# Graph network and mixture of experts on one core: where VectorE loads its bin registers

## The chip, the cores and the metric

The kernel runs on one core of a Trainium2 chip. The metric is the device time of one execution in microseconds (us); of the kernel before there are three runs. One further execution was profiled, and all rows of the trace come from it. TensorE multiplies matrices, VectorE and ScalarE work on rows of up to 128 partitions, GpSimd computes slowly but also writes the descriptors of indirect transfers, SyncE only issues transfers. Each engine has a sequencer that reads the program in order, does register work itself and hands the engine's instructions on.

## What is computed

There are 6250 nodes of 256 features and 100000 edges, sorted by destination, with one weight each. After a layer norm of the nodes, each edge gives a message:

```
x   = concat(h[dst], h[src], weight)
msg = silu(x @ mW1 + mb1)
msg = layer_norm(msg, ln_g, ln_b)
msg = silu(msg @ mW2 + mb2)
agg = segment_sum(msg, dst, 6250)
h   = h + silu(concat(h, agg) @ uW1 + ub1) @ uW2 + ub2
```

Then follows a mixture of 8 experts with top-2 routing over all nodes. The change touches the messages alone.

## The kernel before, in words

`gnn_ffn` runs five stages one after the other: `nodes_and_sort` (node products and a sort of the edges into tiles of 128, each tile with destinations in one bin of 126 nodes), `messages`, `update`, `route` and `experts`. The change lies in `messages`.

In `messages` two tiles (256 edges) make a group; there are 419 groups. Every engine runs its own program, a software pipeline in which turn n handles different steps of different groups; `live(d)` says that group n - d exists. `pipeline` writes out 16 turns, then loops over turns and writes out the rest; on VectorE the loop's body holds 8 turns, on the other engines 16. Buffers form rings of RING = 8 groups, or of two. The order of the work on an engine is the order in which `step` writes it; semaphores join the engines.

Of a group g, in the order of its life:

- GpSimd, turn g: waits until the ring's buffer is free, then issues two indirect transfers (L1010) that gather 256 rows of 256 numbers from DRAM into `rows`. GpSimd writes their descriptors itself.
- VectorE, turn g: compares the tile's places with a ramp and gets `onehot` (L1176), and copies two further columns (L1180).
- TensorE transposes `onehot` (turn g), and multiplies it with the rows of the bin (turn g + 1) into `ps_pre`.
- VectorE, turn g + 1: waits for that product and, at L1213, for the landing of the gathered rows; adds the two (L1215). ScalarE applies silu (L1070).
- VectorE, turn g + 2: statistics (L1189), gathered into mean and variance (L1207), after which GpSimd adds the epsilon (L1017, "the scaling" below) and takes the power -0.5 (L1020, "the power").
- VectorE, turn g + 4: the shift of the norm (L1167, two small instructions). ScalarE normalises with it (L1043), TensorE transposes the rows.
- ScalarE and VectorE split the result into two parts (t_hi L1065, t_lo L1199, VectorE in turn g + 5, with a wait set up at L1198); TensorE multiplies with mW2; ScalarE applies silu (L1049); TensorE, turn g + 6, multiplies the messages with `onehot` into `ps_agg`.
- VectorE, turn g + 7: adds the two halves of `ps_agg` to the row of the tile's bin in `node_rows` (L1159, `add_sums`, once for each tile). Which bin that is stands in the table `tile_bin` in SBUF, and VectorE has to load it into a register: `value_load` at L1183, one for each tile, which becomes register operations, a load and an assertion on the sequencer (the table of bins is complete before the stage begins).

So VectorE's turn n, as written, is: shift of group n - 4; comparison and copy of group n; the two register loads and the first sum of group n - 7; statistics of n - 2; second sum of n - 7; t_lo of n - 5; mean and variance of n - 2; the addition of the gathered rows of n - 1. GpSimd's turn n is: the two gathers of group n, then scaling and power of group n - 2.

Of the kernel before, what the change touches and what calls it, by code (L numbers as in the profile page):

```python
# [13 lines left out]
ds = bass.ds  # L14
# [10 lines left out]
BINS = -(-NODES // BIN)  # L25
# [891 lines left out]
def messages(nc, dram, node_rows, ident, kept):  # L917
# [6 lines left out]
    with ExitStack() as ctx:  # L924
        def sb(name, shape, dt=F32):
            return ctx.enter_context(nc.sbuf_tensor(name, shape, dt))
# [4 lines left out]
        tile_bin = sb("tile_bin", [1, TABLE_P * TABLE_C], I32)  # L931
# [47 lines left out]
        def pipeline(engine, step, last, turns=2):  # L979

            for n in range(2 * RING):
                step(n // RING, n % RING, lambda d: n - d >= 0)
            whole_turns = (GROUPS - 1) // (turns * RING) * turns
            with engine.Fori(2 // turns, whole_turns // turns) as j:
                for turn in range(turns):
                    for r in range(RING):
                        step(turns * j + turn if turns > 1 else j, r, lambda d: True)
            for n in range(whole_turns * RING, GROUPS + last):
                step(n // RING, n % RING, lambda d: n - d < GROUPS)

        @block.sync
        def _(sp):
            sp.dma_start(tile_bin[:], one_row(dram["tile_bins"])).then_inc(table_in, 16)
            sp.wait_ge(table_in, 16)
# [149 lines left out]
        @block.vector  # L1144
        def _(dve):
            nc.vector.memset(one[:], 1.0).then_inc(added, 1)
            dve.wait_ge(table_in, 16)

            def step(j, r, live):
                n = RING * j + r  # L1150
                b = {}

                def add_sums(i, d):
                    g = n - d
                    dve.wait_ge(part_ready, g + 1)

                    dve.wait_ge(added, 2 * g + i + 1)
                    sums = node_rows[0:BIN, ds(b[i], 1), :]
                    nc.vector.tensor_tensor(sums, sums, ps_agg[0:BIN, i * D:(i + 1) * D]  # L1159
                                            .rearrange("p (o f) -> p o f", o=1), ALU.add).then_inc(added, 1)  # L1160

                if live(4):

                    g, q = n - 4, (r - 4) % RING
                    dve.wait_ge(rstd_ready, g + 1)
                    for i in range(2):
                        sh = nc.vector.scalar_tensor_tensor(  # L1167
                            out=shift[:, q, i:i + 1], in0=mv[:, q, i, 0:1], scalar=rstd[:, q, i:i + 1], in1=one[:],
                            op0=ALU.mult, op1=ALU.subtract, reverse1=True)
                    sh.then_inc(shift_ready, 1)  # L1170
                if live(0):
                    if live(RING):

                        dve.wait_ge(part_ready, n - RING + 1)
                    tiles = slots[:, ds(2 * n, 2), :]
                    nc.vector.tensor_tensor(  # L1176
                        onehot[:, r, :, 0:BIN],
                        iota[:, 0:BIN].rearrange("p (o n) -> p o n", o=1).broadcast_to([P, 2, BIN]),
                        tiles[:, :, 1:2].broadcast_to([P, 2, BIN]), ALU.is_equal)
                    nc.vector.tensor_copy(onehot[:, r, :, BIN:P], tiles[:, :, 2:4]).then_inc(onehot_ready, 1)  # L1180
                if live(7):
                    for i in range(2):
                        b[i] = dve.value_load(tile_bin[0:1, ds(2 * (n - 7) + i, 1)], min_val=0, max_val=BINS - 1)  # L1183
                    add_sums(0, 7)
                if live(2):
                    g, q = n - 2, (r - 2) % RING
                    dve.wait_ge(silu_ready, g + 1)
                    for i in range(2):
                        nc.vector.bn_stats(st6[:, i, :], rows[q][:, i, :]).then_inc(tile_stats, 1)  # L1189
                if live(7):  # L1190
                    add_sums(1, 7)
                if live(5):

                    g, k = n - 5, (r - 5) % 2
                    dve.wait_ge(hi_ready, g + 1)
                    if live(2):

                        dve.wait_ge(tile_stats, 2 * (n - 2) + 2)  # L1198
                    nc.vector.tensor_tensor(t_lo[:, k].rearrange("p i c e -> p (i c e)"), ps_rt[k][:],  # L1199
                                            t_hi[:, k].rearrange("p i c e -> p (i c e)").bitcast(F32),  # L1200
                                            ALU.subtract).then_inc(lo_ready, 1)
                if live(2):
                    g, q = n - 2, (r - 2) % RING
                    if not live(5):
                        dve.wait_ge(tile_stats, 2 * g + 2)
                    for i in range(2):
                        ag = nc.vector.bn_aggr(mv[:, q, i, :], st6[:, i, :])  # L1207
                    ag.then_inc(stats_ready, 1)
                if live(1):
                    g, q = n - 1, (r - 1) % RING  # L1210
                    dve.wait_ge(a_gathered, g + 1)

                    dve.wait_ge(b_landed[q], 32 * (j + (r >= 1)))  # L1213
                    x = rows[q][:].rearrange("p i f -> p (i f)")
                    nc.vector.tensor_tensor(x, x, ps_pre[q % 2][:], ALU.add).then_inc(pre_ready, 1)  # L1215

            pipeline(dve, step, 7, turns=1)

def update(nc, t, dram, node_rows, ident, tokens_t, ps_logits, w):
# [613 lines left out]
```

## Time and profile before

| | us |
|---|---|
| median of 3 runs (2935.9 to 2941.3) | 2937.9 |
| the profiled execution, its own time | 2942.1 |
| its span, first to last instruction | 2940.0 |
| busy in the span: TensorE, VectorE, ScalarE, GpSimd | 2410.7, 2230.1, 1852.6, 1589.7 |

The engines are named PE (TensorE), DVE (VectorE), ACT (ScalarE), POOL (GpSimd) in the rows; a q behind the name marks the engine's sequencer. L12 is line 12 of the kernel before. "Idle before" is the time for which the engine stood still ahead of instructions of a group, with the releaser that the profile infers; "issue" stands where it sees no semaphore that ended the wait. Times in a time line are from the start of the span. The messages run from about 610 to 2150 us; the prediction reads the stretch from 700 to 2000 us, and turns within it.

### The profile page before, as it was taken

The page shows a single profiled execution, that of the slowest core. Times are in us where ns is not written, and L with a number is a line of the kernel's source. Part 1 is how long each engine was busy: PE and PEld are TensorE (multiplying, and loading weights), DVE is VectorE, ACT ScalarE, POOL GpSimd, SP SyncE. Part 2 cuts the span into 40 slices and gives each one's busy share as a digit, 9 for nine tenths or more (in the row PEclk, how much of TensorE's full clock was granted, in tenths as well). Part 3 has the DMA queues.
Part 4 walks back from the last instruction along what each step waited for, and adds up shares of the span by engine and source line. Part 5 has one row for each costly group of instructions (what it writes and reads, how often), then busy time and mean ns, then how long its engine had stood idle before and what let it go on. Part 6 is the DMA issues. An engine that isn't in the chain of part 4 may idle for free. (4 is left out here: it accounts for less than half of the span.)

```text
span 2940.0 us, 71060 instructions
## 1 busy us (share of the span) xinstructions
PE 2410.7 (82%) x17442; PEld 2252.2 (77%) x17443; DVE 2230.1 (76%) x6896; ACT 1852.6 (63%) x4148; POOL 1589.7 (54%) x2124
## 2 busy tenths in 40 slices
PE   0000990089999999999999999999979699999999
PEld 0000880079999999999999999999869599999999
DVE  9991670279999999999999999999846755555555
ACT  5430220168888888888888888888835555555554
POOL 0017777568788787887878878788725300000000
PEclk9999995589999999999999999999989899999999
DMA  4000450022222222222222222222343100000000
GB/s 147 0 2 9 128 147 9 12 87 73 71 74 72 71 71 71 73 72 71 73 71 72 73 71 72 71 73 71 68 122 93 27 11 11 11 11 11 11 11 14
DMA packets 110142, 169.39 MB, mean 58 GB/s; under 512 B 27419, under 2 KB 81821, under 8 KB 109960
## 3 DMA queue, kind: packets, MB, share of 16 engines
q0 software_dynamic: 48832, 112.23, 13.7%
q1 hardware_dynamic: 59156, 55.09, 6.2%
q10 hardware_dynamic: 2100, 1.45, 0.2%
q8 instruction: 23, 0.38, 0.1%
q14 instruction: 31, 0.25, 0.0%
HBM read 138.66 MB, written 29.79 MB: 57 GB/s over the span
## 5 line engine op out<-in xcount | busy, mean ns | idle before, releaser
L1010 POOL DMA_INDIRECT rows<-b_rows,dst_row x838 | 838.2, 1000 | 231.3 <-issue 144.8
L1137 PE MATMUL ps_z<-w_hi,t_hi 128*128 128x256 f32 x1676 | 547.1, 326 | 0.0
L1124 PE MATMUL ps_agg<-rows,onehot 128*126 128x256 f32 x1676 | 454.5, 394 | 17.8 <-DVE node_rows L1159 15.0
L1138 PE MATMUL ps_z<-w_lo,t_hi 128*128 128x256 f32 x1676 | 468.0, 279 | 0.0
L1139 PE MATMUL ps_z<-w_hi,t_lo 128*128 128x256 f32 x1676 | 467.7, 279 | 0.0
L1043 ACT ACTIVATE rows<-rows,shift,rstd_m 128x256 f32<-128x256 f32 x838 | 452.7, 588 | 0.2 <-DVE shift L1167 0.2
L1159 DVE TENSOR_TENSOR node_rows<-node_rows,ps_agg 126x256 f32 x838 | 345.5, 412 | 105.3 <-issue 88.1
L438 POOL DMA_INDIRECT sorted_edges<-pay,place x245 | 241.3, 985 | 279.0 <-DVE place L780 199.5
L1070 ACT ACTIVATE rows<-rows 128x512 f32<-128x512 f32 x419 | 265.1, 633 | 187.1 <-DVE rows L1215 182.3
L1124 PEld LDWEIGHTS ps_agg<-rows,onehot 128*126 128x126 f32 x1676 | 281.2, 187 | 73.4 <-DVE node_rows L1159 22.5
L1785 DVE TENSOR_TENSOR g_lo<-g,g_hi 128x504 fp32r<-128x504 f32 x200 | 136.8, 684 | 253.2 <-ACT g_hi L1703 253.2
L1020 POOL TENSOR_TENSOR rstd_m<-mv_m,half_m 128x2 f32<-128x2 f32 x419 | 307.8, 735 | 34.9
L1137 PEld LDWEIGHTS ps_z<-w_hi,t_hi 128*128 128x128 f32 x1676 | 315.8, 188 | 11.7
L1138 PEld LDWEIGHTS ps_z<-w_lo,t_hi 128*128 128x128 f32 x1676 | 315.7, 188 | 10.8
L1696 ACT ACTIVATE g<-ps_h,b 128x252 f32<-128x252 f32 x400 | 166.2, 466 | 242.0 <-PE ps_h L1731 242.0
L1139 PEld LDWEIGHTS ps_z<-w_hi,t_lo 128*128 128x128 f32 x1676 | 314.4, 188 | 0.0
L1189 DVE BATCH_NORM_STATS2 st_m<-rows 128x6 f32<-128x256 f32 x838 | 312.6, 415 | 1.8 <-ACT rows L1070 1.8
L1199 DVE TENSOR_TENSOR t_lo<-ps_rt,t_hi 128x512 fp32r<-128x512 f32 x419 | 286.6, 684 | 0.2
L1215 DVE TENSOR_TENSOR rows<-rows,ps_pre 128x512 f32<-128x512 f32 x419 | 275.3, 657 | 12.3 <-DMA rows<-b_rows,dst_row 12.2
L1065 ACT ACTIVATE t_hi<-ps_rt 128x512 fp32r<-128x512 f32 x419 | 250.2, 597 | 21.0 <-PE ps_rt L1113 2.3
L1113 PE MATMUL ps_rt<-ident,rows 128*128 128x128 f32 x1676 | 254.1, 274 | 4.4 <-ACT rows L1043 4.2
L1092 PE MATMUL ps_pre<-a_hi,onehot_t 128*128 x838 | 240.7, 309 | 9.2 <-issue 6.0
(274 smaller groups left out, 5997.3 us busy)
## 6 DMA issues: line engine op xcount, KB each, us to landing
rows<-b_rows,dst_row POOLq DMA_INDIRECT x838
b_rows<-b_out SPq DMA_DIRECT2D x50, 126.0 KB
u_rows<-u_out SPq DMA_DIRECT2D x50, 126.0 KB
xh_rows<-xh_out SPq DMA_DIRECT2D x50, 126.0 KB
u_row<-u_rows SPq DMA_DIRECT2D x50, 126.0 KB
xh_row<-xh_rows SPq DMA_DIRECT2D x50, 126.0 KB
node_rows<-in_x SPq DMA_DIRECT2D x1, 6174.0 KB
out_rows<-node_rows SPq DMA_DIRECT2D x49, 126.0 KB
```

The costliest lines, as they stand in the source:

```text
L1010: nc.gpsimd.indirect_dma_start(rows[r][:, i, :], None, dram["b_rows"], bass.IndirectOffsetOnAxis(ap=dst_row[:, r, i:i + 1], axis=0)).then_ ...
L1020: nc.gpsimd.tensor_tensor(rstd[:, q, :], mv[:, q, :, 1], half[:], ALU.pow).then_inc(rstd_ready, 1)
L1043: nm = nc.scalar.activation(rows[q][:, i, :], rows[q][:, i, :], ACT.Identity, bias=shift[:, q, i:i + 1], scale=rstd[:, q, i:i + 1])
L1070: nc.scalar.activation(x[:], x[:], ACT.Silu).then_inc(silu_ready, 1)
L1124: mm = pe.matmul(ps_agg[0:BIN, i * D:(i + 1) * D], onehot[:, q, i, 0:BIN], rows[q][:, i, :], start=True, stop=True)
L1137: pe.matmul(z, t_hi[:, k, i, c, :], w2_hi[:, c, :], start=(c == 0), stop=False)
L1138: pe.matmul(z, t_hi[:, k, i, c, :], w2_lo[:, c, :], start=False, stop=False)
L1139: mm = pe.matmul(z, t_lo[:, k, i, c, :], w2_hi[:, c, :], start=False, stop=(c == KC - 1))
L1159: nc.vector.tensor_tensor(sums, sums, ps_agg[0:BIN, i * D:(i + 1) * D] .rearrange("p (o f) -> p o f", o=1), ALU.add).then_inc(added, 1)
L1189: nc.vector.bn_stats(st6[:, i, :], rows[q][:, i, :]).then_inc(tile_stats, 1)
L1199: nc.vector.tensor_tensor(t_lo[:, k].rearrange("p i c e -> p (i c e)"), ps_rt[k][:], t_hi[:, k].rearrange("p i c e -> p (i c e)").bitcast( ...
L1215: nc.vector.tensor_tensor(x, x, ps_pre[q % 2][:], ALU.add).then_inc(pre_ready, 1)
```

## The change

In VectorE's turn the two register loads of the bins of group n - 7 move from right ahead of the first sum to the head of the turn, ahead of the shift of group n - 4. Behind them stand now the two instructions of the shift, the comparison and the copy, then the sum.

```diff
@@ -1159,6 +1159,9 @@
                     nc.vector.tensor_tensor(sums, sums, ps_agg[0:BIN, i * D:(i + 1) * D]
                                             .rearrange("p (o f) -> p o f", o=1), ALU.add).then_inc(added, 1)
 
+                if live(7):
+                    for i in range(2):
+                        b[i] = dve.value_load(tile_bin[0:1, ds(2 * (n - 7) + i, 1)], min_val=0, max_val=BINS - 1)
                 if live(4):
 
                     g, q = n - 4, (r - 4) % RING
@@ -1179,8 +1182,6 @@
                         tiles[:, :, 1:2].broadcast_to([P, 2, BIN]), ALU.is_equal)
                     nc.vector.tensor_copy(onehot[:, r, :, BIN:P], tiles[:, :, 2:4]).then_inc(onehot_ready, 1)
                 if live(7):
-                    for i in range(2):
-                        b[i] = dve.value_load(tile_bin[0:1, ds(2 * (n - 7) + i, 1)], min_val=0, max_val=BINS - 1)
                     add_sums(0, 7)
                 if live(2):
                     g, q = n - 2, (r - 2) % RING
```

## Rows read from the trace of the kernel before

**Rows 1.** The page, part 1: busy time of each engine

```profile
PE 2410.7 (82%) x17442; PEld 2252.2 (77%) x17443; DVE 2230.1 (76%) x6896; ACT 1852.6 (63%) x4148; POOL 1589.7 (54%) x2124
```

**Rows 2.** List of groups, VectorE, 700 to 2000 us: busy, mean ns | idle before

```profile
L1159 DVE TENSOR_TENSOR node_rows<-node_rows,ps_agg 126x256 f32 x713 | 293.9, 412 | 82.5 <-issue 74.1
```

**Rows 3.** List of groups, GpSimd, 700 to 2000 us

```profile
L1010 POOL DMA_INDIRECT rows<-b_rows,dst_row x713 | 713.4, 1001 | 197.1 <-issue 120.0 <-DVE mv_m L1207 77.1
L1020 POOL TENSOR_TENSOR rstd_m<-mv_m,half_m 128x2 f32<-128x2 f32 x356 | 260.0, 730 | 29.7
L1017 POOL TENSOR_SCALAR mv_m<-mv_m 128x2 f32<-128x2 f32 x356 | 74.5, 209 | 25.4
```

**Rows 4.** Time line of GpSimd, 901 to 909 us: start, duration, [idle before <-releaser]

```profile
901.85 0.97 POOL L1010 DMA_INDIRECT rows<-b_rows,dst_row  x1 [0.30 <-DVE mv_m L1207]
902.88 0.20 POOL L1017 TENSOR_SCALAR mv_m<-mv_m 128x2 f32<-128x2 f32 x1
...
904.07 1.04 POOL L1010 DMA_INDIRECT rows<-b_rows,dst_row  x1 [0.19 <-issue]
905.41 0.96 POOL L1010 DMA_INDIRECT rows<-b_rows,dst_row  x1 [0.31 <-DVE mv_m L1207]
906.44 0.19 POOL L1017 TENSOR_SCALAR mv_m<-mv_m 128x2 f32<-128x2 f32 x1
```

**Rows 5.** Time line of GpSimd, 800 to 804.5 us: a pause

```profile
804.38 1.03 POOL L1010 DMA_INDIRECT rows<-b_rows,dst_row  x1 [1.84 <-DVE mv_m L1207]
```

**Rows 6.** VectorE's sequencer, by line, near 901 and 1312: ns min/median/max, first, last start

```profile
L1213 DVEq EVENT_SEMAPHORE  x2: 21/21/21, 901.1 to 904.6; - x2
...
L1198 DVEq ALU_OP  x1: 40/40/40, 903.8 to 903.8; - x1
...
L1198 DVEq ALU_OP  x1: 40/40/40, 1312.6 to 1312.6; - x1
...
L1213 DVEq EVENT_SEMAPHORE  x1: 21/21/21, 1313.2 to 1313.2; - x1
...
L1183 DVEq FUSED_REGOPS  x4: 57/124/190, 901.6 to 902.7; - x4
L1183 DVEq TENSOR_LOAD <-tile_bin x2: 299/302/305, 901.6 to 902.4; - x2
L1183 DVEq SEQ_ASSERT  x2: 23/23/23, 902.2 to 902.9; - x2
```

**Rows 7.** Time line of VectorE, 901 to 906 us

```profile
901.70 0.66 DVE L1215 TENSOR_TENSOR rows<-rows,ps_pre 128x512 f32<-128x512 f32 x1
902.27 0.35 DVE L1167 SCALAR_TENSOR_TENSOR shift<-mv_m,rstd_m,one_m 128x1 f32<-128x1 f32 x2
902.53 0.42 DVE L1176 TENSOR_TENSOR onehot<-iota,slots 128x252 f32<-128x252 f32 x1
902.86 0.17 DVE L1180 COPY onehot<-slots 128x4 f32 x1
903.16 0.42 DVE L1159 TENSOR_TENSOR node_rows<-node_rows,ps_agg 126x256 f32 x1
```

**Rows 8.** Time line of ScalarE, 901 to 905 us

```profile
903.02 1.08 ACT L1043 ACTIVATE rows<-rows,shift,rstd_m 128x256 f32<-128x256 f32 x2
```

**Rows 9.** Time line of all engines, 1307.4 to 1312 us

```profile
1307.55 0.49 POOL L1017 TENSOR_SCALAR mv_m<-mv_m 128x2 f32<-128x2 f32 x1
1307.57 0.41 DVE L1176 TENSOR_TENSOR onehot<-iota,slots 128x252 f32<-128x252 f32 x1
...
1311.63 0.41 DVE L1176 TENSOR_TENSOR onehot<-iota,slots 128x252 f32<-128x252 f32 x1
1311.73 0.91 POOL L1020 TENSOR_TENSOR rstd_m<-mv_m,half_m 128x2 f32<-128x2 f32 x1
```

**Rows 10.** Two GpSimd lines, 700 to 2000 us: ns min/median/max, first and last start

```profile
L1017 POOL TENSOR_SCALAR mv_m<-mv_m x356: 189/193/491, 702.2 to 1997.3; 128x2 f32<-128x2 f32 x178
...
L1020 POOL TENSOR_TENSOR rstd_m<-mv_m,half_m x356: 712/717/1031, 702.5 to 1997.5; 128x2 f32<-128x2 f32 x178
```

## The prediction

> **What bounds the kernel now.** The page comes first: TensorE is busy 82% of the span, VectorE 76%, GpSimd 54% [rows 1]. These are shares over several stages, and the change touches only the stage of the messages, so I read that stage alone, in a stretch of 1300 us that holds 356 groups, 3.65 us each. The list of VectorE's groups shows the stall that the changed lines produce: ahead of the sum into node_rows VectorE sat idle 82.5 us, 74.1 of it put down to "issue" [rows 2], that is 0.23 us a group. That looks like the prize. Whether it is one depends on who sets the pace, so I read the same list for GpSimd: gathers 713.4 busy and 197.1 idle before them, the power 260.0 and 29.7, the small scaling 74.5 and 25.4 [rows 3]. These six make 1300.1 us, as a list of one engine must; what matters is that the idle parts are fixed. In the time line each second gather stands 0.30 us behind the first and the next first gather 0.19 us behind the power, in every group, whatever the releaser beside it [rows 4]. From scaling to scaling that is 3.56 us (902.88 to 906.44) with no wait in it. A pause of 1.84 us now and then [rows 5] and stretched instructions (below) bring it to 3.65. **GpSimd never waits for anybody; its queue is the clock of this stage**, at 54% of the page's span.
>
> VectorE follows that clock through the landing of the gathered rows. The gather that ends at 902.82 (901.85 + 0.97) [rows 4] is followed by the sequencer's step on L1213, the wait for the landing, at 904.6, 1.8 us later; L1213 stands 0.8 us behind L1198, where 0.6 is enough when nothing is missing (1312.6 to 1313.2) [rows 6]. So each turn VectorE's sequencer waits some 0.2 us for the landing. I call the moment it passes L1213 T; in the turn shown T is 901.1 [rows 6]. From T on the sequencer works in order: it issues L1215 and the two shifts, sets up and issues the comparison L1176 and the copy L1180, then runs the two register loads (first register operation 901.6, last assertion 902.9, with its setup and checks 1.4 us for the pair, of which the loads themselves are 2 x 0.30) [rows 6], then issues the sum, which starts at 903.16, T + 2.1 [rows 7]. The engine had finished its queue by 903.03 (the copy starts at 902.86 and takes 0.17), hence the stall.
>
> **The change, part by part.** Nothing is added or removed: the same register operations, two loads and two assertions now stand between L1215 and the shifts, not between the copy and the sum. No DMA and no semaphore moves.
> - The sequencer's way from T to the sum is the same work in another order, so the sum can't be issued earlier than T + 2.1. Term: 0.
> - What stands behind the loads now starts after them. The block begins at about T + 0.1 and ends at T + 1.5; the shift starts there (before: 902.27, T + 1.2), the comparison 0.26 later at T + 1.8 (before: 902.53, T + 1.4), the copy 0.33 after that at T + 2.1, and the sum behind the copy at T + 2.2 or, at the latest, T + 2.3 [rows 7]. The stall moves from the sum to the shift and the turn can grow by 0.1 to 0.2 us. What hides it is the 0.2 us for which the sequencer waited for the landing. Term: 0; with that cover gone 0.1 us a group, 42 us over the 419 groups, at most twice that.
> - The shift ends 0.3 us later. ScalarE's normalisation, its reader, began at 903.02 [rows 8], 0.40 us after the pair of shifts was over (902.27 + 0.35 [rows 7]). Term: 0, hidden by the activation that ScalarE runs meanwhile; up to 0.1 us a group if that cover is thinner than it looks.
> - The comparison L1176 comes 0.35 us later against GpSimd's clock, and this is where the time goes. When a GpSimd instruction starts just before or while L1176 runs, it is stretched to the end of L1176: the scaling at 1307.55 took 0.49 us beside the comparison of 1307.57 (0.41), ending 0.06 after it; the power at 1311.73 took 0.91 beside the comparison of 1311.63 [rows 9]. Undisturbed they take 0.19 and 0.71 (minimum and median), at most 0.49 and 1.03 [rows 10]. Their means, 209 and 730 ns [rows 3], show that it happens seldom now: 0.019 + 0.018 us a group.
>
> That last term is worked out from T. A gather pair ends at time 0; it lands at 1.8, which is T. The comparison now starts at 1.8 + 1.8 = 3.6 and ends at 4.02; a scaling that starts inside it ends at 4.08. The scaling behind the next gather pair starts one period P later, at P + 0.06, which at P = 3.56 is 3.62: just inside the comparison. It then takes 4.08 - P - 0.06, and P = 3.56 - 0.19 + (4.02 - P), which gives P = 3.70, 0.14 us more. The stretch doesn't become the full 0.30 because a longer period moves the scaling back through the comparison. Before, the comparison ran from 3.25 to 3.67, and a scaling that starts at 3.62 needs until 3.81 anyway: nothing to stretch, as the row at 902.88 (0.20) shows [rows 4]. I count the term for 5 turns of 8: VectorE's loop closes every 8th turn, where the sum comes late, and in that turn and the two that catch up it is not the landing that releases VectorE; those are the turns that are stretched already. 0.14 x 5/8 is 0.085 us a group, x 419 groups: **36 us**. Bounds: nothing, if the phases miss each other; 0.14 in all groups, 59 us.
>
> A rule of the Trainium skill speaks against the change at this point: "SBUF — State Buffer", section "Who interferes with whom", has GpSimd and VectorE take a shared pair of ports by an exclusive lock, which a VectorE instruction with two SBUF inputs also takes. The comparison has two such inputs, the sum has one, and [rows 9] agree for the comparison. By the rule the shift, also with two SBUF inputs, would stretch GpSimd too; then the window is 0.26 us wider and the upper bound the nearer one.
>
> Sum: 0 + 0 + 0 + 36. The profiled execution took 2942.1 us with a span of 2940.0, 4.2 above the median of the runs, 2937.9. Against it I expect 2978, against the median **2974 us**.
>
> **The rivals.**
> - *GpSimd stays the clock and nothing hits it*: 2938 us. For it: the position of the comparison is known to about 0.1 us only, and 0.2 us earlier would miss the scaling. Against it: the scaling starts almost exactly where the comparison would lie, and the landing scatters anyway. Here belongs a rule of the Trainium skill, "Advanced Engine Details and Errata", section "Engine Queue Depths": VectorE's queue holds 8 instructions, so a sequencer that runs far ahead would hide 1.4 us of loads wherever they stand. By that rule the time would be 2938. The rows show the sequencer only as far ahead as the wait at L1213 lets it: at T the engine has little left, since L1215 starts at 901.70, 0.6 after T [rows 7].
> - *Faster*: the stall at the sum goes and the stage follows. If VectorE were the clock, 0.23 x 419 = 96 us would go, to 2842. GpSimd forbids it; what can go is its stretching, if the comparison leaves the instructions that it meets today: 0.037 x 419 = 15 us, 2922. The point that decides is whether the comparison ends before the scaling or starts after the power has begun.
> - *Slower by more*: the comparison comes still later, at 0.3 us beyond my reckoning, and meets the start of the power, which costs 0.2 (0.91 against 0.71): 84 us, 3022. It would need the shifts to wait for something besides the loads.
>
> **How the numbers follow.** The forecast's mechanism gets 0.63, the larger loss 0.07, no change 0.20, faster 0.10. Slower by over 0.2% (6 us, about what a measurement of this kernel can tell from no change) is then 0.70, within it 0.20, faster 0.10. The range goes from 2931, which takes in no change and a small gain, to 3000, the stretch in all groups (59 us) with a little besides; outside lie the full gain and most of the larger loss, with the tails of the forecast under 2 in 10.
>
> **What would show it.** Right: VectorE's idle time by "issue" moves from L1159 to L1167, about 0.3 us a group; L1017's mean rises from 209 ns to 270 or more with a maximum still near 490; L1020 stays near 730; GpSimd's gaps of 0.30 and 0.19 stay; the period goes from 3.65 to about 3.74 us. The forecast is wrong if L1017's mean stays, or if GpSimd begins to show gaps beyond its fixed ones, which would make VectorE the clock.

## The result and the profile after

The changed kernel takes 2969.3 us (median of 5, 2968.7 to 2972.2) against 2938.4 (median of 5, 2935.9 to 2941.3): a ratio of 1.0107, 95% interval 1.0092 to 1.0121. It is 31 us slower; 2974 had been forecast, 36 us slower. In the changed kernel L1017 and L1020 are still GpSimd's scaling and power; VectorE's loads stand at L1164, the shift at L1170, the comparison at L1179, the wait for the landing at L1214.

The page of the changed kernel: its span and its busy times (before: 2940.0, [rows 1]).

```profile
span 2969.9 us, 71010 instructions
...
PE 2443.9 (82%) x17442; PEld 2258.5 (76%) x17443; DVE 2224.7 (75%) x6896; ACT 1858.1 (63%) x4148; POOL 1615.9 (54%) x2124
```

The shares are the same as before to a per cent: nothing on the page says where 30 us went. The lists of groups of the stretch from 700 to 2000 us do, GpSimd's first (busy, mean ns | idle before):

```profile
L1010 POOL DMA_INDIRECT rows<-b_rows,dst_row x698 | 697.1, 999 | 191.3 <-issue 107.0 <-DVE mv_m L1208 84.1 <-ACT dst_row L1029 0.2
L1020 POOL TENSOR_TENSOR rstd_m<-mv_m,half_m 128x2 f32<-128x2 f32 x349 | 258.1, 739 | 29.1
L1017 POOL TENSOR_SCALAR mv_m<-mv_m 128x2 f32<-128x2 f32 x349 | 99.9, 286 | 25.0
```

The stretch holds 349 groups instead of 356, 3.72 us each instead of 3.65; 0.073 us more, times 419 groups, is 31 us, the whole loss. Against [rows 3] the scaling L1017 went from 209 to 286 ns, 0.077 a group, the power L1020 from 730 to 739, 0.009; gathers with their gaps take (697.1 + 191.3) / 349 = 2.55 us a group against 2.56. The six numbers still make 1300 us, and the gaps in the time line are still 0.19 and 0.30. The scaling by itself, ns min/median/max:

```profile
L1017 POOL TENSOR_SCALAR mv_m<-mv_m x349: 187/267/529, 700.8 to 1997.7; 128x2 f32<-128x2 f32 x175
```

The scaling's minimum is as before [rows 10], its median went from 193 to 267. VectorE's list:

```profile
L1159 DVE TENSOR_TENSOR node_rows<-node_rows,ps_agg 126x256 f32 x698 | 284.3, 407 | 0.0
...
L1170 DVE SCALAR_TENSOR_TENSOR shift<-mv_m,rstd_m,one_m 128x1 f32<-128x1 f32 x698 | 122.2, 217 | 110.7 <-issue 107.5
```

The stall left the sum (82.5 us before, [rows 2]) and stands ahead of the shift, 110.7 us, 107.5 of it by "issue"; the change did what it says and a stall remained. One turn shows the positions. VectorE's sequencer (first and last start), VectorE and GpSimd:

```profile
L1214 DVEq EVENT_SEMAPHORE  x1: 21/21/21, 900.3 to 900.3; - x1
...
L1164 DVEq FUSED_REGOPS  x4: 57/124/190, 900.4 to 901.5; - x4
L1164 DVEq TENSOR_LOAD <-tile_bin x2: 299/306/314, 900.5 to 901.2; - x2
L1164 DVEq SEQ_ASSERT  x2: 23/23/23, 901.0 to 901.7; - x2
```

```profile
901.81 0.35 DVE L1170 SCALAR_TENSOR_TENSOR shift<-mv_m,rstd_m,one_m 128x1 f32<-128x1 f32 x2 [0.47 <-issue]
902.07 0.42 DVE L1179 TENSOR_TENSOR onehot<-iota,slots 128x252 f32<-128x252 f32 x1
902.40 0.16 DVE L1183 COPY onehot<-slots 128x4 f32 x1
902.48 0.41 DVE L1159 TENSOR_TENSOR node_rows<-node_rows,ps_agg 126x256 f32 x1
...
905.61 0.41 DVE L1179 TENSOR_TENSOR onehot<-iota,slots 128x252 f32<-128x252 f32 x1
```

```profile
902.13 0.41 POOL L1017 TENSOR_SCALAR mv_m<-mv_m 128x2 f32<-128x2 f32 x1
...
903.53 1.03 POOL L1010 DMA_INDIRECT rows<-b_rows,dst_row  x1 [0.19 <-issue]
904.87 0.97 POOL L1010 DMA_INDIRECT rows<-b_rows,dst_row  x1 [0.30 <-DVE mv_m L1208]
905.90 0.21 POOL L1017 TENSOR_SCALAR mv_m<-mv_m 128x2 f32<-128x2 f32 x1
```

The sequencer passes L1214 at 900.3, so T = 900.3. The loads run until 901.7, the shift starts at T + 1.5, the comparison at T + 1.8, the sum at T + 2.2, where before it had been T + 1.2, T + 1.4 and T + 2.1 [rows 6, 7]. The scaling starts at 902.13, 0.06 into the comparison of 902.07 (0.42), and ends at 902.54, 0.05 behind it: 0.41 us instead of 0.19. One turn on, with 3.77 us from scaling to scaling, it starts at 905.90, where the comparison of 905.61 has 0.12 us left, and takes 0.21.

This turn is no exception. Over the turns of the stretch the comparison starts a median of 1.79 us behind the wait at L1214, where it was 1.43 behind L1213 before. Of 349 scalings, 220 take more than 230 ns (338 on average), against 49 of 356 before, and each of the 220 ends 0.04 to 0.13 us behind the end of a comparison, 0.05 on average. The copy that follows the comparison is not what holds them: of the scalings of the kernel before, 71 began between the end of the comparison and the end of the copy, and they took 192 ns on average and 196 at most.

### The profile page after: what moved, and what is told of

Read it like the earlier page. It is cut to its first block and busy times, and to the rows that moved or that the text cites. A ratio compares the mean times of both kernels' runs of the same rounds, so it can differ in the third digit from the quotient of the medians.

```text
span 2969.9 us, 71010 instructions
## 1 busy us (share of the span) xinstructions
PE 2443.9 (82%) x17442; PEld 2258.5 (76%) x17443; DVE 2224.7 (75%) x6896; ACT 1858.1 (63%) x4148; POOL 1615.9 (54%) x2124
## 5 line engine op out<-in xcount | busy, mean ns | idle before, releaser
L1020 POOL TENSOR_TENSOR rstd_m<-mv_m,half_m 128x2 f32<-128x2 f32 x419 | 309.4, 738 | 34.9
```

The source lines that it names most:

```text
L1020: nc.gpsimd.tensor_tensor(rstd[:, q, :], mv[:, q, :, 1], half[:], ALU.pow).then_inc(rstd_ready, 1)
```

## The experiments

Each ratio is against runs of the kernel before on the same chip.

**The comparison early, the shift late.** Comparison and copy go ahead of the loads in the changed kernel:

```diff
+                if live(0):
...
+                    nc.vector.tensor_copy(onehot[:, r, :, BIN:P], tiles[:, :, 2:4]).then_inc(onehot_ready, 1)
                 if live(7):
                     for i in range(2):
                         b[i] = dve.value_load(tile_bin[0:1, ds(2 * (n - 7) + i, 1)], min_val=0, max_val=BINS - 1)
                 if live(4):
...
                     sh.then_inc(shift_ready, 1)
-                if live(0):
...
-                    nc.vector.tensor_copy(onehot[:, r, :, BIN:P], tiles[:, :, 2:4]).then_inc(onehot_ready, 1)
                 if live(7):
                     add_sums(0, 7)
```

> Edit: the changed kernel, with comparison and copy taken ahead of the register loads; the shift stays behind the loads. Theory A (the comparison comes late and stretches GpSimd's scaling, and GpSimd is the clock): the comparison now starts earlier than in either kernel, so L1017's mean falls back to about 0.20 us from 0.286 and the period to 3.62 to 3.65 us: 2925 to 2940 us. Theory B (the late shift holds up ScalarE's normalisation, and that chain costs the time): the shift is as late as in the changed kernel or later, so the time stays at 2965 to 2985 us and ScalarE's wait on the shift stays or grows. Theory C (VectorE's turn grew and VectorE is the clock): the stall behind the loads stays, 2965 to 2985 us.

It took 2943.0 us, ratio 1.0009 (0.9999 to 1.0018): the loss is gone. From GpSimd's list and VectorE's, one turn of each in the time line, and who waited for whom:

```profile
L1017 POOL TENSOR_SCALAR mv_m<-mv_m 128x2 f32<-128x2 f32 x357 | 74.4, 209 | 25.5
```

```profile
L1180 DVE SCALAR_TENSOR_TENSOR shift<-mv_m,rstd_m,one_m 128x1 f32<-128x1 f32 x714 | 126.0, 218 | 66.2 <-issue 54.0
```

```profile
904.58 0.19 POOL L1017 TENSOR_SCALAR mv_m<-mv_m 128x2 f32<-128x2 f32 x1
...
904.56 0.35 DVE L1180 SCALAR_TENSOR_TENSOR shift<-mv_m,rstd_m,one_m 128x1 f32<-128x1 f32 x2
```

```profile
ACT rows L1043 <- DVE shift L1180: 87.4, 234, 1.3
```

The scaling is back at 209 ns. VectorE still stalls ahead of the shift, for 66.2 us, and ScalarE's normalisation now waits for the shift 87.4 us, against 22.8 in the changed kernel:

```profile
ACT rows L1043 <- DVE shift L1170: 22.8, 63, 0.9
```

So neither a late shift nor a stall behind the loads costs time; both rivals fall, with the time 3 us above the range that theory A gave, inside what the runs of the kernel before scatter.

The scaling now runs beside the shift, as the time line shows, and is hardly stretched by it: 194 scalings of the stretch met a shift and neither the comparison nor its copy, and they took 194 ns on average and 244 at most.

**The loads between shift and comparison.** The counterpart: the shift early, the comparison late.

```diff
-                if live(7):
-                    for i in range(2):
-                        b[i] = dve.value_load(tile_bin[0:1, ds(2 * (n - 7) + i, 1)], min_val=0, max_val=BINS - 1)
                 if live(4):
...
                     sh.then_inc(shift_ready, 1)
+                if live(7):
+                    for i in range(2):
+                        b[i] = dve.value_load(tile_bin[0:1, ds(2 * (n - 7) + i, 1)], min_val=0, max_val=BINS - 1)
                 if live(0):
```

> Edit: the changed kernel with the loads between shift and comparison, so the shift is early again and the comparison as late as the loads make it. Theory A: the comparison starts some 0.1 us earlier than in the changed kernel (the shifts no longer stand between loads and comparison, but the loads start later by their issue), so most of the stretch stays: L1017's mean 0.24 to 0.28 us, 2950 to 2970 us. Theory B: the shift is back where it was, 2938 us. Theory C: 2965 us or more.

2962.8 us, ratio 1.0073 (1.0056 to 1.0090). GpSimd, VectorE and ScalarE:

```profile
L1017 POOL TENSOR_SCALAR mv_m<-mv_m 128x2 f32<-128x2 f32 x351 | 93.4, 266 | 25.4 <-DVE mv_m L1208 0.5
```

```profile
L1179 DVE TENSOR_TENSOR onehot<-iota,slots 128x252 f32<-128x252 f32 x351 | 148.3, 423 | 101.5 <-issue 95.6 <-PE ps_agg L1124 1.1
```

```profile
L1043 ACT ACTIVATE rows<-rows,shift,rstd_m 128x256 f32<-128x256 f32 x702 | 379.1, 587 | 0.0
```

ScalarE's normalisation waits for nothing, and the time is lost all the same, with the scaling at 266 ns. The pair of runs separates the shift from the comparison: the time goes with the comparison and its copy, which moved together, and not with the shift.

**Without the scaling.** The next two leave out the epsilon of the message's norm, so GpSimd has one instruction less; lines behind it stand 3 earlier.

```diff
-                    nc.gpsimd.tensor_scalar(mv[:, q, :, 1], mv[:, q, :, 1], 1.0, LN_EPS, ALU.mult,
-                                            ALU.add).then_inc(eps_added, 1)
-                    pool.wait_ge(eps_added, g + 1)
```

> Leaves out the addition of the epsilon to the variance of the message's norm (L1017 on GpSimd), in the changed kernel. Theory A: GpSimd, the clock, loses 0.286 + 0.08 us a group; then VectorE, whose turn can't go below about 3.36 us and has the loop's edge every 8th turn (3.47 on average), takes over: 3.45 to 3.55 us a group, 2860 to 2900 us, and GpSimd shows gaps that end with VectorE's mean and variance. Theory C (VectorE is already the clock): no more than 10 us gained, 2958 us or more.

> The same omission in the kernel before. Theory A: GpSimd loses 0.21 + 0.08 us a group of 3.65; VectorE takes over at 3.42 to 3.5 us a group: 2845 to 2880 us, 0 to 25 us below the same omission in the changed kernel. Theory C: no more than 10 us gained.

The changed kernel took 2880.2 us (ratio 0.9789, 0.9773 to 0.9805), the kernel before 2875.0 (0.9771, 0.9755 to 0.9788). GpSimd's list, of the changed kernel and of the one before:

```profile
L1010 POOL DMA_INDIRECT rows<-b_rows,dst_row x744 | 766.0, 1030 | 203.3 <-issue 178.8 <-ACT dst_row L1026 12.5 <-DVE mv_m L1205 12.0
L1017 POOL TENSOR_TENSOR rstd_m<-mv_m,half_m 128x2 f32<-128x2 f32 x372 | 267.0, 718 | 64.4 <-DVE mv_m L1205 25.7
```

```profile
L1010 POOL DMA_INDIRECT rows<-b_rows,dst_row x745 | 735.2, 987 | 203.5 <-issue 169.6 <-DVE mv_m L1204 12.3 <-ACT dst_row L1026 11.8
L1017 POOL TENSOR_TENSOR rstd_m<-mv_m,half_m 128x2 f32<-128x2 f32 x373 | 270.2, 724 | 91.5 <-DVE mv_m L1204 73.3
```

The scaling and the gap ahead of it had taken 0.36 and 0.28 us a group; without them a group takes 1300 / 372 = 3.49 us in both kernels, and by the ratios some 93 and 67 us are gone from the whole. So GpSimd was the clock; now it has waits ahead of the power that end with VectorE's mean (25.7 and 73.3 us), which it didn't have before. That VectorE sets the pace now is an inference here, tested for the kernel before in the last run; in the changed kernel VectorE waits as long for GpSimd's power (24.8 us ahead of the shift) as GpSimd for the mean. The change is worth 5 us here, and the two intervals overlap.

**Shorter loads.** The run-time check of the loaded value goes, in the changed kernel and in the kernel before:

```diff
-                        b[i] = dve.value_load(tile_bin[0:1, ds(2 * (n - 7) + i, 1)], min_val=0, max_val=BINS - 1)
+                        b[i] = nc.s_assert_within(
+                            dve.value_load(tile_bin[0:1, ds(2 * (n - 7) + i, 1)]), 0, BINS - 1,
+                            skip_runtime_bounds_check_because="...")
```

> Edit: the changed kernel, its two loads without the run-time check of their bounds, which takes a register operation of 190 ns and an assertion for each. Theory A: the block of loads shrinks from 1.4 to 0.9 us, the shift starts with the end of the addition again and the comparison comes at T + 1.4 or earlier, before the scaling: L1017's mean 0.20 to 0.22 us, VectorE's idle time by issue ahead of the shift nearly gone, 2925 to 2945 us. Theory that the position of the loads alone costs the time, whatever their length: 2969 us.

> The same edit in the kernel before. Theory A: VectorE's stall ahead of the sum (0.23 us a group) goes, but GpSimd keeps the clock, so what can go is only the stretching, at most 15 us: 2922 to 2940 us. Theory C (VectorE is the clock): the stall is worth up to 96 us, 2845 to 2900 us.

2935.1 us (0.9981, 0.9972 to 0.9990) and 2927.0 us (0.9957, 0.9943 to 0.9970). The changed kernel's scaling and shift, then GpSimd and the sum of the kernel before:

```profile
L1017 POOL TENSOR_SCALAR mv_m<-mv_m 128x2 f32<-128x2 f32 x358 | 76.3, 213 | 25.7
```

```profile
L1172 DVE SCALAR_TENSOR_TENSOR shift<-mv_m,rstd_m,one_m 128x1 f32<-128x1 f32 x716 | 125.3, 216 | 70.7 <-issue 62.5
```

```profile
L1010 POOL DMA_INDIRECT rows<-b_rows,dst_row x720 | 719.3, 999 | 199.2 <-issue 185.6 <-DVE mv_m L1209 13.4 <-PE ps_agg L1124 0.2
L1020 POOL TENSOR_TENSOR rstd_m<-mv_m,half_m 128x2 f32<-128x2 f32 x360 | 257.3, 715 | 30.0
L1017 POOL TENSOR_SCALAR mv_m<-mv_m 128x2 f32<-128x2 f32 x360 | 69.0, 192 | 25.8
```

```profile
L1159 DVE TENSOR_TENSOR node_rows<-node_rows,ps_agg 126x256 f32 x720 | 295.4, 410 | 40.6 <-issue 28.5
```

With the shorter block the changed kernel is as fast as the kernel before, though the loads stand where they stood. The change is not free even so: against the kernel before without its check it still loses 8 us, where it had lost 31, and the scaling's 213 against 192 ns make 9 of them. The scalings that are still stretched, 48 of 358, lie but for three in one turn of the eight of VectorE's loop. Nearly two thirds of VectorE's stall are left (70.7 of 110.7 us), where it had been expected to be nearly gone, and cost nothing. In the kernel before the scaling falls to 192 ns and the power to 715: next to no stretch is left in it, and (17 + 15) ns x 419 is 13 us, against 14 measured (2941.2 of the runs beside it). Half of the stall ahead of the sum went too (82.5 to 40.6) and brought nothing that GpSimd's list doesn't show.

**The comparison with one tensor input.** In both kernels:

```diff
-                    nc.vector.tensor_tensor(
-                        onehot[:, r, :, 0:BIN],
-                        iota[:, 0:BIN].rearrange("p (o n) -> p o n", o=1).broadcast_to([P, 2, BIN]),
-                        tiles[:, :, 1:2].broadcast_to([P, 2, BIN]), ALU.is_equal)
+                    for i in range(2):
+                        nc.vector.tensor_scalar(
+                            onehot[:, r, i, 0:BIN], iota[:, 0:BIN],
+                            slots[:, ds(2 * n + i, 1), 1:2].rearrange("p o f -> p (o f)"), None, ALU.is_equal)
```

> Edit: the changed kernel, its comparison written as two instructions with one tensor input and a scalar for each partition, in place of one instruction with two tensor inputs in SBUF. Theory A in its form that two inputs in SBUF are what stretches GpSimd: no stretch behind them, L1017's mean 0.19 to 0.21 us, 2920 to 2940 us. If any wide VectorE instruction at that place stretches GpSimd, L1017 stays stretched as far as the new pair is as long as the old one: 2950 to 2970 us.

> The same edit in the kernel before. Theory A: the stretching that the kernel before still has (0.019 and 0.018 us a group) goes: 2920 to 2936 us. Otherwise 2938 us.

2945.8 us (1.0018, 1.0009 to 1.0027) and 2945.5 us (1.0017, 1.0007 to 1.0026). The changed kernel's scaling, power and comparison, then the two GpSimd lines of the kernel before:

```profile
L1020 POOL TENSOR_TENSOR rstd_m<-mv_m,half_m 128x2 f32<-128x2 f32 x355 | 263.2, 741 | 29.6
L1017 POOL TENSOR_SCALAR mv_m<-mv_m 128x2 f32<-128x2 f32 x356 | 77.1, 217 | 26.0 <-DVE mv_m L1208 0.6
```

```profile
L1180 DVE TENSOR_SCALAR onehot<-iota,slots 128x126 f32<-128x126 f32 x710 | 168.8, 280 | 0.0
```

```profile
L1020 POOL TENSOR_TENSOR rstd_m<-mv_m,half_m 128x2 f32<-128x2 f32 x355 | 258.7, 729 | 29.6
L1017 POOL TENSOR_SCALAR mv_m<-mv_m 128x2 f32<-128x2 f32 x354 | 80.8, 228 | 25.3
```

Both expectations of the narrow form of the theory are missed, and 2945.8 lies between the two ranges given for the changed kernel. By the ratios the changed kernel gains 26 us, but the kernel before loses 5, and in both the scaling is stretched, to 217 and 228 ns; in the changed kernel the power stays stretched, at 741. One turn of the kernel before with the new comparison:

```profile
699.63 0.31 POOL L1017 TENSOR_SCALAR mv_m<-mv_m 128x2 f32<-128x2 f32 x1
...
699.61 0.47 DVE L1177 TENSOR_SCALAR onehot<-iota,slots 128x126 f32<-128x126 f32 x2
```

The scaling ends 0.05 us behind the first of the two comparisons (about 0.28 us each), and 40 others of this run end at that place too, before their copy has begun. An instruction with a single tensor input stretches GpSimd too; being 280 ns long instead of 415 it does so for less time, and in the kernel before it is met more often: 126 of 354 scalings take more than 230 ns, against 49 of 356. The Trainium skill, "SBUF — State Buffer", section "Who interferes with whom", names both forms of the comparison: two inputs in SBUF, and scalar forms that run in a mode with two ports. These runs agree with it for the comparison; the mode itself is in no row. They don't agree for the shift, which has two inputs in SBUF as well: beside it, in the run with the comparison first, the scaling took 194 ns on average.

**GpSimd's order, with VectorE untouched.** The changed kernel, with scaling and power between the two gathers and one turn later:

```diff
-                    for i in range(2):
-                        nc.gpsimd.indirect_dma_start(...)
-                if live(2):
+                    gather(r, 0)
+                if live(3):
 
-                    g, q = n - 2, (r - 2) % RING
+                    g, q = n - 3, (r - 3) % RING
...
                     nc.gpsimd.tensor_tensor(rstd[:, q, :], ..., ALU.pow).then_inc(rstd_ready, 1)
+                if live(0):
+                    gather(r, 1)
```

> Edit: the changed kernel with VectorE's program untouched; GpSimd does the scaling and the power between its two gathers instead of behind them, and one turn later (group n - 3). Theory A: the scaling starts some 2.3 us ahead of the comparison of its turn and meets neither it nor the one before; L1017's mean 0.19 to 0.21 us, the power 0.72, the period 3.60 to 3.64 us, 2920 to 2938 us, though VectorE keeps its whole stall ahead of the shift. If VectorE's order itself costs the time, 2969 us stays.

2917.9 us, ratio 0.9930 (0.9917 to 0.9944). GpSimd and the shift:

```profile
L1002 POOL DMA_INDIRECT rows<-b_rows,dst_row x723 | 732.5, 1013 | 185.1 <-issue 173.1 <-DVE mv_m L1212 8.0 <-PE ps_agg L1128 4.1
L1022 POOL TENSOR_TENSOR rstd_m<-mv_m,half_m 128x2 f32<-128x2 f32 x362 | 258.7, 715 | 30.2
L1019 POOL TENSOR_SCALAR mv_m<-mv_m 128x2 f32<-128x2 f32 x361 | 68.6, 190 | 25.9
```

```profile
L1174 DVE SCALAR_TENSOR_TENSOR shift<-mv_m,rstd_m,one_m 128x1 f32<-128x1 f32 x722 | 127.3, 217 | 72.7 <-issue 62.3
```

VectorE's program is the slow one and its stall ahead of the shift is still 72.7 us; the scaling is at 190 ns, and 51 us are gone against the changed kernel. The scaling now runs beside VectorE's statistics:

```profile
904.35 0.19 POOL L1019 TENSOR_SCALAR mv_m<-mv_m 128x2 f32<-128x2 f32 x1
...
903.77 0.74 DVE L1194 BATCH_NORM_STATS2 st_m<-rows 128x6 f32<-128x256 f32 x2
```

They read and write SBUF at 4 bytes an element, have one tensor input and nothing in PSUM, and are each as long as the comparison, yet 340 scalings beside them took 190 ns on average and 194 at most. So it isn't any wide SBUF instruction that stretches GpSimd. The time is 2 us beyond the range of the theory; the next run shows where they come from.

> Edit: the kernel before with GpSimd's order of the last run and the loads without their check. Theory A: GpSimd has no stretch left in either, so both together give what the missing check alone gave, 2922 to 2932 us. A gain beyond 2918 us would mean that something besides GpSimd's own work sets the pace.

2905.8 us, ratio 0.9890 (0.9875 to 0.9905), the fastest of the kernels that compute everything, and clearly below the 2918 that GpSimd's stretches alone allowed. The gathers and what GpSimd waited ahead of them, in this run and in the kernel before without the check:

```profile
L1002 POOL DMA_INDIRECT rows<-b_rows,dst_row x729 | 729.0, 1000 | 186.6 <-issue 125.4 <-DVE mv_m L1213 55.2 <-PE ps_agg L1128 5.9
```

```profile
POOL rows L1002 <- issue: 125.4, 435, 0.9
```

```profile
POOL rows L1010 <- issue: 185.6, 675, 1.8
```

The two have the same scaling (190 and 192 ns) and the same power (715). But gathers and gaps take (729.0 + 186.6) / 364 = 2.515 us a group against (719.3 + 199.2) / 360 = 2.551; 0.036 x 419 is 15 of the 20 us that separate the ratios 0.9957 and 0.9890. They are two of GpSimd's own gaps. The pause of [rows 5] comes in every 50th group of both, but with other work between the gathers it is 0.9 us long, not 1.8; it stands ahead of the second gather in both. And in the kernel before every 16th group, where GpSimd's loop closes, has a gap of 0.52 to 0.59 us ahead of its first gather, like this one in the time line:

```profile
1297.82 1.04 POOL L1010 DMA_INDIRECT rows<-b_rows,dst_row  x1 [0.52 <-issue]
```

In the new order the loop closes between two gathers of different groups, and no gap there is above 0.31 us. Beyond the gap that stands there otherwise the pause adds 1.54 us (1.84 - 0.30) in the old order and 0.74 (0.93 - 0.19) in the new, and the loop's edge 0.34 in the old alone: (1.54 - 0.74) / 50 + 0.34 / 16 = 0.037 us a group, the 0.036 above. So "GpSimd's own work" in the expectation was too narrow: its gaps belong to the pace as well, and they aren't as fixed as I took them to be. What the pause is stays open.

**The same stall where VectorE is the clock.** The last run leaves out the epsilon again, in the kernel before, and takes the shorter loads.

> Leaves out the addition of the epsilon, as the runs on it did, in the kernel before, and the loads have no check. There VectorE is the clock or close to it (3.49 us a group, 0.10 of it idle by issue ahead of the sum), so here the shorter loads should pay: 3.38 to 3.44 us a group, 2835 to 2858 us. If GpSimd sets the pace there too, 2865 to 2875 us.

2840.6 us, ratio 0.9669 (0.9655 to 0.9684), against 2875.0, ratio 0.9771, with the full loads. The sum, first of the run with the full loads, then of this one:

```profile
L1156 DVE TENSOR_TENSOR node_rows<-node_rows,ps_agg 126x256 f32 x745 | 304.9, 409 | 39.4 <-issue 35.4
```

```profile
L1156 DVE TENSOR_TENSOR node_rows<-node_rows,ps_agg 126x256 f32 x761 | 309.1, 406 | 21.4 <-issue 20.7
```

Here the same edit brings 30 us by the ratios, against 13 or 14 where GpSimd was the clock. A group takes 0.07 us less (1300 / 381 against 1300 / 373), and 0.05 of it is stall that went from ahead of the sum (39.4 to 21.4 us). In these runs the stall by "issue" paid for its removal only where VectorE set the pace.

## Why the prediction was right

- **The clock.** That GpSimd sets the pace, although it is busy for 54% of the span and VectorE for 76%, was read from fixed gaps in its time line. The runs without the scaling show it: 0.16 us a group gained, and GpSimd starts to wait.
- **The sequencer's way.** The block of loads was to end at T + 1.5, the comparison to start at T + 1.8, the sum at T + 2.2. All three hold to 0.1 us. Costing the move at nothing for VectorE held as well: the loss is the stretch in GpSimd's list, which leaves nothing for the 110.7 us of stall, and stalls of 66.2 and 72.7 us cost no time in the run with the comparison first and the run with GpSimd's other order.
- **The late shift.** Costed at nothing, at most 0.1 us a group. ScalarE waits for it 22.8 us in the stretch; with four times that (87.4) the time was that of the kernel before. Its cover was thinner than the 0.40 us suggested, but the engine behind it has room.
- **The stretch.** Forecast 0.085 us a group, all of it in the scaling; measured 0.077 in the scaling and 0.009 in the power. What separates 36 us forecast from 31 measured is 0.012 us a group less in the gathers and their gaps. A stretched scaling was reckoned 0.14 us longer than an undisturbed one, because a longer period moves it back through the comparison; the 220 are 0.15 longer on average, with a median of all of 267 ns and not 490.
- **Luck in the count.** 220 of 349 is 5 in 8, but not for the reason given. The prediction took five turns of VectorE's loop to be stretched each time, and three to be stretched already. In the trace seven of the eight places in the loop have stretched scalings, each in about half to 0.86 of its turns; one place has none, and it is the long turn (4.1 us), in which the comparison comes 0.32 us behind the scaling's start. Before, 38 of the 49 lay in two places, in half of their turns or fewer.
- **The wording of the cause.** "Stretched to the end" of the comparison holds for the scaling. The power of 1311.73 ended at 1312.64, 0.60 us behind the comparison [rows 9]; it was made 0.20 longer (0.91 against 0.71). The shift, which by the rule named there would have widened the window, stretched next to nothing, so it gave the larger bound no weight.
- **The rivals.** No change needed the phases to miss; 0.35 us decided that they met, and without the check, 0.5 us less of loads, they miss again in seven turns of eight. "Faster" was priced at 15 us, the stretch that the kernel before still had; the shorter loads took it, 14 us. The price of 96 us for VectorE's stall stayed out of reach in every kernel whose clock was GpSimd. Engine queues that hide the loads wherever they stand didn't show: a stall stood behind the loads in every kernel whose clock was GpSimd, wherever the loads were.
- **Not foreseen.** That one tensor input is no protection, that every 16th group has a gap of more than 0.5 us where 0.19 was said to stand in every group, and that this gap and GpSimd's pause depend on the order of its work; none of it bore on the forecast.

## What to carry to other kernels

Moving a register load ahead didn't shorten the sequencer's way; it moved the idle time to the instruction that then stood behind it, and what followed came later against the other engines. Look for the engine whose gaps are the same in every turn, however low its busy share, and ask of each shifted instruction whether it now runs beside one of that engine's. With GpSimd as the clock, the position of one comparison on VectorE was worth more than VectorE's own stalls; shortening the load or rearranging GpSimd moved the two apart here, and both together gave 32 us against the kernel before.

## What the runs showed of the hardware that was not expected

A comparison of 126 columns by a scalar for each partition, input and output in SBUF, stretched a GpSimd scaling from 190 to about 220 ns on average (347 at most in the changed kernel's run, where it had been 529), much as the form with two tensor inputs does. Neither the statistics of 256 columns (190 ns beside them) nor the shift with its two inputs in SBUF (194) nor the copy of 4 columns (192) did so. GpSimd's gap between two indirect gathers of 128 rows was 0.30 us, but 1.84 in every 50th group; with some 1 us of other work between the gathers the longest gap was 0.93. The check of a loaded register's bounds costs the sequencer a register operation of 190 ns and an assertion of 23, together 0.21 us beside the 0.30 us of the load itself; with the gaps between them, two loads start 0.7 us apart with it and 0.4 without.
